# Writing out the loop over the turns in a four-layer kernel

### Which function is being tuned?

```python
def mamba(x):                                        # x: (8, 512, 256), 512 inner features
    hidden, gate = jnp.split(x @ in_proj_w, 2, axis=-1)
    hs = silu(conv4(hidden) + conv_b)
    dt, Bm, Cm = split(hs @ x_proj_w)                # 128, 16 and 16 features, each with rms norm
    dt = softplus(dt @ dt_proj_w + dt_proj_b)
    s = exp(dt * A) * s + dt * hs * Bm               # over 512 steps, 16 states per feature
    y = (sum(s * Cm) + hs * D_param) * silu(gate)
    return y @ out_proj_w

def attention_ffn(x):                                # 16 heads of 16, causal; 1024 inner features
    attn = softmax(causal(q @ k.T / 4)) @ v @ Wo.T
    mod = 0.1 * tanh(attn @ A)
    h = rmsnorm(x)
    g = silu(h @ W_in.T + mod * (h @ A) @ B)
    return x + (g * (h @ W_up.T)) @ W_down.T

def gated_linear_attention(x): ...                   # 4 heads, chunks of 64 tokens
def experts(x): ...                                  # router, top 4 of 32, 96 inner features each
```

### What was edited?

On all five engines the hardware loop becomes a Python loop, so that the six turns stand in the program one behind the other and the turn is a number where it was a register. What is computed, the order of the steps, the buffers and the places of the waits are the same; waits compare with constants, and there is no branch. The diff in full, but for the lines around it:

```diff
-            with sp.Fori(1, BATCH - 1) as turn:
+            for turn in range(1, BATCH - 1):
                 weave(rest_io(turn), scan_in(turn + 1), ORDER["SP"])
...
-            with pool.Fori(1, BATCH - 1) as turn:
+            for turn in range(1, BATCH - 1):
                 weave(rest_part(turn), scan_part(turn + 1, turn - 1), ORDER["POOL"])
...
-            with act.Fori(1, BATCH - 1) as turn:
+            for turn in range(1, BATCH - 1):
                 weave(rest_part(turn), scan_part(turn + 1, turn - 1), ORDER["ACT"])
...
-            with dve.Fori(1, BATCH - 1) as turn:
+            for turn in range(1, BATCH - 1):
                 weave(rest_part(turn), scan_part(turn + 1, turn - 1), ORDER["DVE"])
...
-            with pe.Fori(1, BATCH - 1) as turn:
+            for turn in range(1, BATCH - 1):
                 weave(rest_part(turn), scan_part(turn + 1, turn - 1), ORDER["PE"])
```

### What does the profiler show before the change?

The page is one execution under the profiler, slowest core; times in us unless marked ns, Lnnn a source line. Parts: engine busy times, 40 slices in busy tenths (PEclk is TensorE's granted clock), DMA queues, the critical chain, the costliest instruction groups (busy, mean ns, idle before and its releaser), DMA issues. The chain is left out here.

```text
span 3008.5 us, 39858 instructions
## 1 busy us (share of the span) xinstructions
PE 2371.7 (79%) x12305; PEld 1421.7 (47%) x12305; DVE 2159.8 (72%) x3017; ACT 1385.5 (46%) x2217; POOL 577.3 (19%) x569
## 2 busy tenths in 40 slices
PE   4448796879778977887698859787878788988991
PEld 2344354535453445444544545355435453566771
DVE  4984898588848984799669975998589752246656
ACT  5323654465435652566346534654365424143330
POOL 4000101120131013111311120212021130025651
PEclk8558897899789987898799989898999789998995
DMA  3320331033102320033113311231033182356657
GB/s 109 112 77 8 101 111 56 15 102 121 62 28 66 124 95 28 35 131 105 43 35 109 114 49 41 95 120 56 9 116 116 54 212 94 104 190 190 208 164 297
DMA packets 136270, 293.27 MB, mean 97 GB/s; under 512 B 14289, under 2 KB 79201, under 8 KB 135793
## 3 DMA queue, kind: packets, MB, share of 16 engines
q1 hardware_dynamic: 122224, 251.96, 25.7%
q0 software_dynamic: 13824, 38.55, 3.5%
HBM read 220.91 MB, written 69.54 MB: 97 GB/s over the span
## 5 line engine op out<-in xcount | busy, mean ns | idle before, releaser
L1367 DVE TENSOR_TENSOR_SCAN scan<-scan 128x1024 f32<-128x1024 f32 x256 | 585.9, 2289 | 30.4 <-ACT scan L1097 22.0
L2047 PE MATMUL bank<-ident,scan 128*128 128x128 f32 x2048 | 326.8, 316 | 177.2 <-DVE scan L1376 166.2
L1097 ACT ACTIVATE scan<-scan 128x511 f32<-128x511 f32 x512 | 337.8, 713 | 172.3 <-DVE scan L1367 171.6
L2047 PEld LDWEIGHTS bank<-ident,scan 128*128 128x128 f32 x2048 | 274.3, 163 | 270.3 <-DVE scan L1376 169.5
L1399 DVE TENSOR_TENSOR scan<-scan 128x1024 f32<-128x1024 f32 x256 | 310.6, 1213 | 30.4 <-PE bank L2047 29.4
L1376 DVE TENSOR_TENSOR scan<-scan 128x1024 f32<-128x1024 f32 x256 | 312.0, 1219 | 7.9 <-DVE rest L1579 7.6
L1936 PE MATMUL bank<-hT,wslot 128*128 128x512 f32 x512 | 246.9, 607 | 0.2
L1541 DVE TENSOR_REDUCE rest<-bank 128x2 f32<-128x1024 f32 (+3 forms) x176 | 196.6, 1126 | 68.0 <-PE bank L2118 64.5
L819 POOL DMA_INDIRECT rows_dram<-stage,slot_at x128 | 166.0, 1297 | 369.1 <-DVE scan L1367 312.0
L1144 ACT ACTIVATE rest<-bank 128x2048 f32<-128x2048 f32 (+3 forms) x128 | 158.2, 1236 | 149.3 <-PE bank L2138 149.2
L1936 PE MATMUL bank<-xT,scan 128*128 128x512 f32 (+1 forms) x352 | 184.8, 672 | 7.9 <-ACT xT L983 5.3
(11 more groups left out here) (341 smaller groups left out, 4178.8 us busy)
## 6 DMA issues: line engine op xcount, KB each, us to landing
scan<-bc_dram SPq DMA_DIRECT2D x256, 512.0 KB, 3.7
wslot<-wt SPq DMA_DIRECT2D x64, 384.0 KB, 3.4
rows_dram<-pad SPq DMA_DIRECT2D x32, 670.0 KB, 3.8
scan<-y_dram SPq DMA_DIRECT2D x32, 512.0 KB, 10.1
rest<-rows_dram SPq DMA_DIRECT2D x108, 134.0 KB, 2.3
scan<-rows_dram SPq DMA_DIRECT2D x52, 134.0 KB, 2.5
scan<-wt SPq DMA_DIRECT2D x4, 1536.0 KB, 14.5
xa<-x SPq DMA_DIRECT2D x8, 512.0 KB, 3.9
```

Source lines behind the costliest of these rows:

```text
L1097: i = a.activation(decay[:, unit % 2, n, 1:], dt[:, c, 1:], ACT.Exp, scale=a_neg[:, c, 2 * pair + n:2 * pair + n + 1])
L1367: d.tensor_tensor_scan(flat, decay[:, unit % 2].rearrange("p n t -> p (n t)"), flat, 0.0, ALU.mult, ALU.add).then_inc(decay_used.sem, 1)
L2047: m = t_.matmul(A.bank(("yT", c))[:, t * P:(t + 1) * P], drive[:, unit % NDRIVE, n, t * P:(t + 1) * P], ident[:, :], is_transpose=True, st ...
```

### What were the times without the change?

| | |
|---|---|
| time, median of 3 runs | 3006.21 us (3005.84 to 3013.2) |
| profiled execution | 3010.3 us, span 3008.5 us |
| instructions in the profile | 39858 |
| TensorE busy | 2371.7 us (79%) |
| TensorE weight load busy | 1421.7 us (47%) |
| VectorE busy | 2159.8 us (72%) |
| ScalarE busy | 1385.5 us (46%) |
| GpSimd busy | 577.3 us (19%) |
| instruction queues of the DMA (q8, q14) | 1.90 and 0.86 MB, 0.3% and 0.1% of the engines' time |

### What happened to the run time?

The edit saved 1.4% of the run time.

The changed kernel took 2974.57 us (median of four runs, 2967.61 to 2976.94), the kernel before 3009.7 us in the runs counted with them (3005.84 to 3026.88). The ratio is 0.9862, with a 95% interval of 0.9836 to 0.9888: faster by 1.4%. That is 35 us against the 3009.7 us, where 15 us had been forecast (2991 against 3006.2 us), and outside the range. The profiled spans are 2974.8 and 3008.5 us, 33.7 apart.

What follows compares the result with a forecast made beforehand. No engine is busy all the time; dependencies meeting at VectorE's statistics of xa set the period. 3006.2 - 13.9 = 2992.3 us, a little more possible from other engines' edges, so 2991 us, range 2983 to 3000 us.

Steps and rivals of the forecast that it cites:

- the five waits without a releaser: Before VectorE's statistics of xa, at the loop's five back edges: 14.9 us in all, about 0.2 us each if written out.
- The other engines' edges: Back edges of engines other than VectorE: they wait for VectorE's result there anyway, so only a little may come in addition.
- no price for register arithmetic: Register arithmetic for the waits in the loop turns goes away when written out; given nothing, as turn 0 took 312.2 us.
- none for new code: In the turns written out, having instructions fetched anew costs nothing visible, by the comparison of turn 0 with the loop turns.
- The feared slower supply of instructions: Six written-out turns: TensorE's or another engine's instruction supply falls behind, 4 us more a turn, about 3016 us; slower given 0.04.
- is paid in full: At VectorE's statistics of xa, on which all work of the next turn hangs: a pause there is paid in full; 13.9 us less.
- turn 0 (312.2 us) and the mean of six turns: Written-out turn 0 at 312.2 us against loop turns at 311.2 us each, less 13.9 us: register arithmetic and new code cost nothing.

### Why was the prediction wrong?

**Right: where the pause was and what it was worth by itself.** The prediction took the five waits without a releaser before VectorE's statistics, 14.9 us, for the cost of going back to the loop's start, and gave 13.9 us to their end. They are gone: the same wait is now 1.2 us over seven places. With only VectorE's loop written out the kernel took 2979.8 us against 3021.4, and with every loop written out but VectorE's 3038.4 us. The other engines' edges were hidden, as said: with only VectorE's loop written out, TensorE's next register instruction still started 3.4 to 3.8 us behind each branch and ScalarE's 2.4 to 2.6 us, and the turns were 307.2 us all the same. The Trainium skill ("Runtime: NRT & Kernel Launch", Instruction fetch mechanics) says that a taken branch to a target outside the instructions at hand waits for a fetch; the pause fits that, 2.5 to 3.6 us in these traces, but no run here separates the fetch from the rest of the jump. That it belongs to the jump and not to the branch as such is seen in another kernel: with a loop for each single turn, whose branch is never taken, it is gone.

**Right: no price for register arithmetic and none for new code.** The prediction gave nothing to either. With the loops of all engines but VectorE kept, and 2226 ALU operations on registers in them, the turns took 307.2 us, as in the changed kernel, which has none. VectorE's own register operations, 1272 of them, were never taken away without its jump; what they cost is bounded by the 0.6 to 1.0 us by which the short turns of the kernel before, less their pauses, exceeded 307.2 us. The feared slower supply of instructions didn't show: the written-out turns are 307.2 us each, shorter than any turn of the loop before.

**Wrong: the step that a pause "is paid in full", as if once and no more, and with it the sum.** The prediction took off 14.9 - 5 x 0.2 = 13.9 us and set the rest of a turn as fixed. The six turns lost 37.8 us, 14.1 of them pauses. Of the other 24 us, 18.8 are one wait: VectorE's for the chunk products of the linear attention (64-row products of TensorE, late in a turn) went from 29.1 to 10.3 us. The main cause of the measured outcome is thus VectorE's back edge, with 14 us directly and the larger part through TensorE's clock. In turns 1, 2 and 6 of the kernel before, TensorE's granted clock was at its lower level (0.5, 1.2 GHz) just while these products ran, and a group of them took 1.11 us; in the other three turns, and in all six of the changed kernel, it was at 1.0 (2.4 GHz) there, and they took 0.65 us. They lie on the path at that place, so three turns were 6 to 7 us longer.

That the pauses bring this on, and that it isn't a by-product of loops, was shown by putting pauses of 1.44 us before five turns of the written-out kernel: 3062.8 us and not 2977.3, 85 us for 7.2 us of pause. One such pause before one turn made that turn 323.95 us and left the next at 307.53. That the clock is the carrier was shown by giving TensorE products that nobody reads in its idle time: with ten at the start of a turn the low clock moved onto the chunk products and the kernel took 3033.1 us; with eight more in the idle time ahead of those products 2986.0 us, with VectorE's work unchanged in both. And with such products at three places in both kernels, the same five pauses cost 15.1 us (3021.5 against 3006.4 us) and not 85.

**The evidence was in the trace, and partly in the rows read.** The prediction took turn 0 (312.2 us) and the mean of six turns (311.2 us, less the pauses) for equal and ended the comparison there. Its own rows already gave turn 1 as 859.02 - 541.21 = 317.8 us, and its window of turn 2 was cut at 313 us where the turn took 316.4. The single turns of the kernel before, at 317.8, 316.4, 310.9, 310.8, 310.7 and 314.6 us, differ by more than their pauses do. Work that repeats should not, and asking for that difference would have led to the chunk products. Turn 0 was no yardstick either: its length was near the others' by chance. It has less work (VectorE is busy 235.5 us in it and 244.0 in turn 2), and the same instructions took 306.2, 312.1 or 320.2 us in the executions profiled later.

**What stays open.** Which turn gets which pattern can't be told ahead, and why the low clock comes in where it does wasn't worked out. Turn 1 of the kernel before was a long one with no edge ahead of it, and turns 3 to 5 had edges and were short. Pauses of 2.9 us cost less than pauses of 1.44 us (3045.5 and 3062.8 us). So the 14 us are what the pauses contain, and the further 20 to 25 are real and repeated in both sets of runs of the changed kernel (ratio 0.986 and 0.984), but a next edit may take them away. The 0.6 to 1.0 us by which turns 3 to 5 were still longer than 307.2 us weren't followed up, nor was a start of the kernel that is 4.8 us later than before.

### What carries over to other kernels?

Before a pause on the path is given a price, cut the trace into the repeated stages and compare them with each other: if equal work comes in two lengths, look at the granted clock and at the durations of one and the same product in both. A small pause on one engine, here VectorE, can move the stretch of low clock onto work that others wait for, and then costs a multiple of itself; the other way round, a change that only shifts things can win or lose more than it contains, so it must be tried and not summed. When a loop is written out, write out that of the engine on the path first, because here it had all of the gain. And look in the trace whether an experiment left in place what it was to keep: the loops of one turn were to keep the register arithmetic, and the recorded instructions showed it gone.

### What did the runs show of the hardware that was not expected?

Going back to the loop's start made VectorE wait 2.5 to 3.6 us each time, entering the loop 0.27 us and leaving it 0.18, where the same wait is 0.17 us in written-out code. The traces record the branches themselves. In the kernel before, the next register instruction behind the branch started 2.9 to 3.8 us later on VectorE, 3.4 to 4.0 on TensorE and 2.4 to 2.7 on ScalarE, which have 613, over 2900 and 379 recorded instructions in a turn, but 0.3 us later on GpSimd and 0.2 on SyncE, which have 117 and 76. A branch that isn't taken, at the end of a loop of one turn, took 0.1 us.

Register arithmetic on the four engines beside VectorE cost nothing that shows: turns 2 to 6 were 307.2 us with 2226 ALU operations on registers in the loops and with none.

Five pauses of 0.5 us cost 37 us, of 1.44 us 85 us, of 2.9 us 68 us and of 4.3 us 80 us: the cost has no order in the size. Without disturbance the turns repeat to within 0.1 us (307.17 to 307.25 us for turns 2 to 6). The same instructions of turn 0 took 312.1 us when their first statistics began at 233.86 us, 320.1 us when they began at 233.25 and 306.2 us when they began at 231.77.

TensorE's granted clock can be at its lower level under full work: at 0.50 for 14 us of the kernel before (812 to 826 us) with TensorE busy for all of them.

More work on TensorE can make a kernel faster or slower: with eight unread products (two matmuls each) added to each turn, one kernel went from 3033.1 to 2986.0 us, and the changed kernel from 2977.3 to 3000.5 us.
